# A three-layer graph kernel: the count units of layer 0 and the blocks of counts of layers 1 and 2 shared out differently over the windows

### Which function is being tuned?

```python
def _rgcn_layer(x, W, root, bias, src, dst, seg):          # seg = kind * N_NODES + dst
    agg = jax.ops.segment_sum(x[src], seg, num_segments=N_REL * N_NODES)
    agg = agg.reshape(N_REL, N_NODES, -1)
    return jnp.einsum('rnd,rde->ne', agg, W) + x @ root + bias

h = x
for l in range(2):
    h = relu(_rgcn_layer(h, weights[l], roots[l], biases[l], src, dst, seg))
h = sigmoid(_rgcn_layer(h, weights[2], roots[2], biases[2], src, dst, seg))
return _layernorm(x + h, axis=-1)
```

### Which lines change?

Layer 0's counts are built in 47 items, 17 of two stages (four units) and 30 of one (two units), where they were 6 items of three, 12 of two and 22 of one, with 7 windows without any. In layers 1 and 2 the shares of groups 0 and 1 change: each now does its 7 blocks in two items, of 4 and 3, in place of four items of 2, 2, 2 and 1, so that the first kind tile comes after window 5 in place of window 9, and the 14 items of one block each stand four windows earlier. As the last windows of layer 0 now build too, their flushes come after the last stores of that layer. After a kind tile three quads of rows are named ahead in place of four.

```diff
-STAGES_OF = 6 * (3,) + 12 * (2,) + 22 * (1,)
+STAGES_OF = 17 * (2,) + 30 * (1,)
...
-SHARES = ((2, 2, 2, 1), (2, 2, 2, 1)) + 2 * (7 * (1,),)
+SHARES = ((4, 3), (4, 3)) + 2 * (7 * (1,),)
...
-AHEAD = 4
+AHEAD = 3
...
-    FRONT = max(STAGES_OF.count(3), sum(len(share) for share in SHARES if 2 in share))
+    FRONT = max(STAGES_OF.count(3), sum(len(share) for share in SHARES if max(share) > 1))
...
-            sp.wait_ge(flushed, 16 * STAGES_OF.count(3) * 3)
+            sp.wait_ge(flushed, 16 * STAGES)
             load_weights(L - 1, last_in)
...
                     after = [lambda: load_block(l, g[0], blocks[0], 1), None]
-                    if len(blocks) == 2:
-                        after = [after[0], lambda: load_block(l, g[0], blocks[1], 0),
-                                 lambda: load_block(l, g[0], blocks[1], 1)]
+                    if len(blocks) > 1:
+                        after = after[0:1]
+                    for b in blocks[1:]:
+                        after += [lambda b=b: load_block(l, g[0], b, 0), lambda b=b: load_block(l, g[0], b, 1)]
...
                     next_store(l, T - 2, TILE[l][T - 2])
                     next_store(l, T - 1, TILE[l][T - 1])
+                if l == 0:
+                    for of in TILE[0][T - 2:T]:
+                        if KT <= of < KT + BUILDS:
+                            flush(of, stage_run(of - KT))
...
                     dense = [None, lambda: dense_part(l, g[0], blocks[0], 1)]
-                    if len(blocks) == 2:
-                        dense += [lambda: dense_part(l, g[0], blocks[1], 0), lambda: dense_part(l, g[0], blocks[1], 1)]
+                    for b in blocks[1:]:
+                        dense += [lambda b=b: dense_part(l, g[0], b, 0), lambda b=b: dense_part(l, g[0], b, 1)]
```

### What does the profiler show before the change?

How to read it: one execution, slowest core, us unless ns; L and a number is a source line. 1 busy time by engine, 2 the same in 40 slices (tenths; PEclk the granted TensorE clock), 3 DMA queues, 4 the chain that set the end, 5 groups by cost and what they waited for, 6 DMA issues and landing times.

```text
span 5588.7 us, 92875 instructions
## 1 busy us (share of the span) xinstructions
PE 4765.9 (85%) x15886; PEld 2903.8 (52%) x15887; DVE 2163.4 (39%) x4917; ACT 505.4 (9%) x1506; POOL 3927.8 (70%) x4072
## 2 busy tenths in 40 slices
PE   8999988888888899878999999889787988886665
PEld 4555544454555555445565555555454555554443
DVE  5121355655565555322233334344222222233333
ACT  2222100000000000000000000000000111111111
POOL 0665557777777777577777766777577777777776
PEclk9999978999999999999999999999989999998777
DMA  5655434455555565566866775555566766654443
GB/s 176 195 168 166 142 91 151 163 191 168 190 198 179 188 197 189 176 185 184 242 202 207 218 222 156 155 166 172 159 191 180 211 182 185 202 160 117 121 120 106
DMA packets 619577, 974.40 MB, mean 174 GB/s; under 512 B 198081, under 2 KB 443469, under 8 KB 619469
## 3 DMA queue, kind: packets, MB, share of 16 engines
q0 software_dynamic: 195072, 532.94, 32.8%
q10 hardware_dynamic: 410324, 428.61, 23.2%
q1 hardware_dynamic: 14073, 11.58, 0.7%
HBM read 728.76 MB, written 244.03 MB: 174 GB/s over the span
## 4 chain that ended last, share of the span: by engine, by line
PE 40%; POOL 30%; issue 16%; DMA 4%; DVEq 3%; DVE 3%; ACTq 2%; POOLq 1%; ACT 0%; SPq 0%
POOL gath L542 30%; PE bank L1274 18%; PE bank L1204 11%; PE bank L1370 6%; DMA gath<-ytab,rowslot 3%; PE bank L1197 2%; PE bank L1341 1%; PE bank L1389 1%; DVEq L372 1%; DVEq L405 1%; ACTq L372 1%; DVE hot L944 1%; DVEq L1051 1%; DVE key_hot L1053 1%; PE bank L1183 0%
## 5 line engine op out<-in xcount | busy, mean ns | idle before, releaser
L542 POOL DMA_INDIRECT gath<-ytab,rowslot x3744 | 3616.8, 966 | 1291.7 <-issue 1103.9
L1274 PE MATMUL bank<-gath,hot 128*128 x9328 | 2529.7, 419 | 573.6 <-SPq L514 435.1
L1274 PEld LDWEIGHTS bank<-gath,hot 128*128 128x128 f32 x9328 | 1830.6, 206 | 1194.6 <-issue 953.0
L944 DVE SCALAR_TENSOR_TENSOR hot<-node_no,base,dst_t 128x256 f32<-128x256 f32 x2142 | 1019.0, 485 | 1842.0 <-PE bank L1274 1808.9
L1370 PE MATMUL bank<-shared 128*128 128x512 f32 x1568 | 708.6, 604 | 39.8 <-DMA shared<-htab 25.8
L1204 PE MATMUL bank<-w_sb,h_t 128*128 128x512 f32 x1568 | 693.1, 595 | 0.0
L631 ACT COPY rowslot<-rows_t x936 | 180.8, 193 | 4093.4 <-PE bank L1274 3550.4
L542 POOL DMA_INDIRECT gath<-in_x,rowslot x320 | 308.2, 963 | 344.6 <-ACT rowslot L611 251.8
L1370 PEld LDWEIGHTS bank<-shared 128*128 128x128 f32 x1568 | 302.5, 195 | 387.4 <-issue 356.3
L1204 PEld LDWEIGHTS bank<-w_sb,h_t 128*128 128x128 f32 x1568 | 300.3, 191 | 336.2 <-issue 329.7
L1204 PE MATMUL bank<-shared,h_t 128*128 128x512 f32 x784 | 345.1, 593 | 0.0
(11 more groups left out here) (202 smaller groups left out, 1029.0 us busy)
## 6 DMA issues: line engine op xcount, KB each, us to landing
ytab<-ystage ACTq DMA_DIRECT2D x294, 512.0 KB
gath<-ytab,rowslot POOLq DMA_INDIRECT x3744, 2.8
shared<-atab ACTq DMA_DIRECT2D x56, 1024.0 KB
atab<-shared ACTq DMA_DIRECT2D x64, 784.0 KB
shared<-atab ACTq DMA_DIRECT2D x56, 768.0 KB
shared<-htab ACTq DMA_DIRECT2D x56, 512.0 KB
shared<-htab ACTq DMA_DIRECT2D x56, 384.0 KB
rtab<-rstage ACTq DMA_DIRECT2D x147, 128.0 KB
```

Source lines behind the costliest of these rows:

```text
L542: pool.indirect_dma_start(out=gath[:, i, :], out_offset=None, in_=table, in_offset=bass.IndirectOffsetOnAxis(ap=rowslot[:, i:i + 1], axis= ...
L944: V.scalar_tensor_tensor(hot[:, 2 * j:2 * j + 2, :], node_no[:, :].unsqueeze(1).broadcast_to([P, 2, P]), base[:, ds(row, 1)], given[:, col ...
L1274: made = mm(acc[:, 0:D], lhsT=hot[:, i, :], rhs=gath_flat[:, ds(of[i], D)], start=False, stop=False)
```

### What were the times without the change?

| what | value |
|---|---|
| median of 3 runs | 5596.32 us (5590.29 to 5598.12) |
| profiled execution, its own time | 5590.57 us |
| its span | 5588.7 us |
| mean granted TensorE clock | 0.936 |
| PE busy | 4765.9 us (85%) |
| POOL busy | 3927.8 us (70%) |
| DVE busy | 2163.4 us (39%) |
| ACT busy | 505.4 us (9%) |
| DMA | 974.40 MB, mean 174 GB/s |
| chain that ended last, by engine | PE 40%, POOL 30%, issue 16%, DMA 4% |

### What was expected?

The prediction took gather issue on GpSimd to bound the kernel. Its terms, -18 + 3 + 8 + 8 + 3 = +4 us, gave 5600 us, no change likeliest, with a range of 5568 to 5640 us.

### Did it help?

Change in run time: +0.33%.

| | before | after |
|---|---|---|
| median of 7 runs | 5596.32 us (5590.29 to 5601.11) | 5611.4 us (5607.37 to 5622.77) |
| ratio | | 1.0033, 95% interval 1.0023 to 1.0043 |
| profiled execution, its own time | 5590.57 us | 5607.68 us |

The account below looks back on a forecast made before the run.

Parts of the forecast that it names:

- the step on the slots: Layers 1 and 2, windows 2 to 5: 89 us more TensorE work, some 60 us idle; excess 30 us mostly fits 32 slots.
- the case with all of layer 0's gain: Strongest faster case: layer 0 regains all 25 us, the flush hides, layer 1 gains 15 us; about 5560 us.
- 5635 us for starved gathers: Slower case: the four blocks in a row starve the gathers in both layers; 5635 us, slower given chance 0.36.
- That GpSimd's gathers bound the kernel: Most of layers 0 and 2 run at the best gather rate, about 112 per 140 us, one per 1.25 us.
- Layer 0's front: Layer 0, windows 2 to 7: units of four an item take out about 43 counting visits; 18 of 25 us regained.
- Layer 0's late units: Layer 0, windows 42 to 48: 14 units ending there add a few visits each, with little TensorE slack; 3 us lost.
- The flush, 8 us: End of layer 0: last two items' flush follows the last stores; ScalarE waits before naming more layer 1 rows; 8 us lost.
- The booked 8 us of layer 2: Layer 2: ScalarE's block loads now wait within a window, so less is held ahead; 8 us lost.
- nearly repaid: Layer 1: the same loss is nearly repaid by lighter windows 6 to 9 and 20 to 23; 3 us lost.

### Why the range held but the step on the slots failed

It said 5600 us, no change likeliest, 5568 to 5640; measured were 5611.4 us and a loss of 0.33%. Its chances (0.34 for no change, 0.36 for slower) leaned a little to slower all the same. For the case with all of layer 0's gain, a hidden flush and 15 us won in layer 1 its own terms give 5567 us, not 5560, and its 5635 us for starved gathers has no sum behind it.

The main cause is TensorE's work: the shares (4, 3) put seven more blocks, 89 us of dense matmuls by the forecast and 86 in the traces, into windows 2 to 5 of each of layers 1 and 2, and right behind them stands the first kind tile (the work on 128 nodes that are done by counts), in which TensorE takes none of the chunks that the gathers bring. The gathers can run ahead by 32 slots, the buffers of one chunk each; ScalarE names their rows four chunks (a quad) at a time, as slots come free. With the old shares alone put back the kernel took 5587.7 us, against 5596.65 for the kernel before on that chip; with the new shares but half of those matmuls left out, 5583.4 us; with 13 of the 14 loads of their blocks left out and the matmuls kept, 5609.8 us.

Term by term, forecast and then traced: layer 0 up to its last 99 gathers -18 and -38.9 us, its late units +3 and +23.0, the flush +8 and +7.6, layer 2 +8 and +13.5, layer 1 +3 and +12.0 (without the flush's part). The sums are +4 and +17. That layer 0 came out near its sum is luck: two misses of 20 us each cancelled.

- **That GpSimd's gathers bound the kernel, one per 1.25 us, was right** for most of it. Layer 2 of the kernel before has 1248 gathers in 1580 us, 1.27 us each. GpSimd counts as busy for only 106 of 140 us in a saturated stretch, since 0.30 us between two gathers is issue time. The Trainium skill, "Perfetto Trace Analysis", section "Identifying the Most-Contended Engine", takes occupancy as a fair measure of how close GpSimd is to its limit; here a stretch at 76% was already there, and the count of gathers told so.
- **Layer 0's front, "I take back 18 us" of 25: under-sized.** The stalls among the first 330 gathers alone were 47 us in the kernel before and 11 after, and the first 400 gathers took 36.6 us less. The forecast had counted only two slices of 140 us and a bit for the start, and the first window alone ended 20 us earlier (at 791 us in place of 812).
- **Layer 0's late units, "3 us lost": under-sized.** They cost 23 us: 10.4 in the last 99 gathers and 12.6 as the longer way from the last gather to the last sum. Both stand in all six traces of this plan (the 99 gathers took 134.4 to 137.3 us, against 124.3; the way was 20.9 to 21.4 us, against 8.4). Gathers at their full rate in the slices before had hidden how little slack the compute side had. Without units in the last 7 windows, but with four in place of two in windows 19 to 25, the kernel took 5580.9 us, only 7 us less than the changed layer 0 with the old shares, and lost the same 23 us between its 600th and its 1000th gather.
- **The flush, 8 us: right.** 5.1 us more from the last sum to the next layer's first gather, and 2.5 us behind its first quad; in the kernel without late flushes both were gone.
- **"The excess of 30 us mostly fits in the 32 slots": this step failed.** It compared 89 us of new work with 60 us of TensorE's idle time and with 40 us of slots, as if both were there for the taking at the end of window 5. What counts there is how late TensorE is and what it does next. The last gather that windows 2 to 5 need is gather 231, counted from 0. Its quad is shared with window 6 and stays held, so 28 slots are free, and gather 260 must wait until TensorE has used the first chunks of window 6. With no stall gather 260 starts 328.7 us after the first. In layer 1 of the changed kernel TensorE ended window 5 at 330.2 us, took no gathered chunk for 31.2 us, and 3.3 us after it took one again the slots came free: 364.7 us, and gather 260 started at 364.5, 36 us late. With half of those matmuls left out the same sum is 309.7 + 31.2 + 3.3 = 344.2, and it started at 344.1. In the kernel before the kind tile came after window 9, and no gather before the 416th was late.
- **In layer 2 the slots explain only a part.** There the kind tile is shorter. The same sum is 312.2 + 17.1 + 3.3 = 332.6 us, 4 us late, but gather 260 started at 341.2, 12.6 us late, as ScalarE, which names the rows and waits for TensorE between two names, had held the gathers in four stalls of 2 to 5 us. With those loads left out and six quads named ahead TensorE ended window 5 at 314.2 us, and 314.2 + 18.8 + 3.3 = 336.3 is when gather 260 started (336.2).
- **The booked 8 us of layer 2, by ScalarE's block loads: the wait was seen rightly, the loads are not what it hangs on, and 13.5 us were measured.** With 13 of 14 loads left out layer 2 took 1593.6 us (1593.3 with them), and with the kind tile's load gone too 1591.5: the loss only moved, to one stall of 10.1 us with one of 2.0 behind it, then to one of 12.2, where ScalarE waited for the same late window 5. With half of the matmuls left out and all loads kept it was 1581.8.
- **Layer 1, "nearly repaid", 3 us: under-sized.** 14.5 us, 2.5 of them the flush's. Window 5 ended 29 us later. The lighter windows later in the layer did repay: from gather 416 on the gathers stood still for 14 us where it had been 37. But 23 us back do not cover some 33 us of new stalls at the front.

What stays open: how much of the loss hangs on ScalarE's order of naming. With six quads named ahead, on top of the loads left out, the kernel was 5.8 us above the kernel before where it had been 17.0 above, and its one trace, of its slowest execution, shows 1.3 us of that in layer 2 and none in layer 1. The change also names three quads ahead in place of four. With the old shares and three quads layers 1 and 2 took 1616.1 and 1579.8 us, as before, but no kernel has the new shares with four. No kernel moved the kind tile by itself; with the tile in its new place and half of the matmuls, layer 2 lost 2 us. And with one execution traced of each kernel, and layer 0 between 1617 and 1634 us from first to last gather in six traces of the same plan, the changed kernel's trace being the shortest, its net gain in layer 0 is good to some ten us; the medians put it at 9 us with the flush. Layers 1 and 2 repeat within 3 us where nothing in them changed.

### What carries over to other kernels?

A buffer between two engines hides a burst only if what the consumer already lags, the burst, and the next thing that it does without consuming fit together; add these up at the end of the burst, not idle time over the stretch. When a wait is the last to end before a stall, ask whether its owner waits for a late engine: taking such waits away one by one moved layer 2's loss here to the next one at the same size, and halving the late engine's work removed it. A trace is one execution: set its time beside the median before you trust its split, as the one trace with six quads named ahead was of the slowest of ten. Work moved to a place where the bounding engine looks saturated is not free there, as the other side may be just as full.

### What did the runs show of the hardware that I had not expected?

Memory traffic did not slow the gathers: a saturated stretch held 112 gathers at 107 GB/s and 111 at 236 and 240 GB/s in two others, one per 1.25 us either way, with 0.94 to 0.95 us of busy time in each. The Trainium skill, "Perfetto Trace Analysis", section "DMA Instruction — SWDGE (GPSIMD)", says that such a profiler end marks the end of descriptor generation and not of the data movement; the trace agrees, as a gather was busy 0.95 us and landed at a median of 2.8 us.
